# A four-stage vision block on eight cores: products per token tile, a whole MLP, and L1 joined in the spectrum

## The chip, the cores and the metric

The kernel runs on all eight cores of one Trainium2 chip. Each core takes one image of the batch of 8, 16 x 16 positions with 192 channels, in fp32, and no core talks to another. The metric is the device time of the slowest core, in microseconds (us). The engines are TensorE (PE in the rows; PEld is its weight load), VectorE (DVE), ScalarE (ACT), GpSimd (POOL) and SyncE (SP), whose queue issues most DMAs.

## What is computed

Four stages run one after the other on the same image:

```python
# L0 and L3: attention in 14x14 windows (image padded to 28x28), 12 heads of 16, then an MLP
y = layernorm(x) * g1 + b1
q, k, v = split(windows(pad(y)) @ qkv_w + qkv_b)
p = softmax(q * hd**-0.5 @ k.T + rel_h + rel_w)          # 196 keys in each window
x = x + unwindow(p @ v @ proj_w + proj_b)
x = x + gelu((layernorm(x) * g2 + b2) @ w1 + c1) @ w2 + c2   # 192 -> 768 -> 192
# L1: a bottleneck of 12 inner values
h = (layernorm(x) * gamma + beta) @ W1 + b1
x = x + (h * sigmoid(1.702 * h)) @ W2 + b2
# L2: two block-diagonal complex layers in the 2-D Fourier spectrum
s = rfft2(x, ortho)
o = softshrink(layer2(relu(layer1(s))), 0.01)
x = x + irfft2(o, ortho)
```

## The kernel before

The 256 positions (tokens) of an image lie in two token tiles of 128 partitions, `x_res[:, t, :]`, t = 0 and 1. All four stages read and update `x_res` in SBUF. Each engine's program is written out by hand and runs strictly in its written order; semaphores tie the engines together. `_pe`, `_dve`, `_act` and `_pool` functions are one engine's part of a step.

`Norm` (from L204) is a layer norm with the turning of its result into channel rows: VectorE takes mean and variance of a tile (`moments_dve`), ScalarE the square root (`std_act`), VectorE the reciprocal and the normalisation (`rstd_dve`, `normalise_dve`), TensorE turns the tile in two transposes (`transposes_pe`), and ScalarE and VectorE save one half of the channels each, with gain and bias, into `xnT` (`save_act`, `save_dve`). In some norms the reciprocal root is a power on GpSimd (`shifted_dve`, `rstd_pool`).

- **Front of L0 and of L3** (`front_pe`, `front_act`, `front_dve`). TensorE turns both tiles, waits until both are saved, and makes two query products and one key product over all 256 tokens (L457). ScalarE loads the table of Exp between its saves of `xnT` and its copies of the queries (L896); the 32 products with the relative positions (L469) wait for both query copies and, in L0, for the eight DMAs of `rel_pos`, which SP's queue issues after the query and key weights. Then come values, scores and the softmax units. In L0 the border values (L920) wait for the value bias that GpSimd copies once a row of `along` has landed.
- **End of attention and MLP** (`save_outputs_dve`, `mlp_pe`, `mlp_act`, `mlp_dve`). VectorE scales the last outputs in one instruction over 256 tokens (L818), the projection (L636) follows, and VectorE adds it tile by tile (L863). The MLP follows a list of steps (L62): hidden slices 0 and 1 for tile 0, then for tile 1, then slices 2 to 5 over both. So TensorE starts (L705) once tile 0 is saved, and ScalarE loads Gelu's table ahead of its save of tile 0. The second product (L695) follows two steps behind, over three banks.
- **L1** (`bottleneck`). Seven idle products (`keep_warm`, products of a zeroed tile that nobody reads, L192) stand ahead of the turning. The inner product has the 12 columns of W1 as its stationary operand and 256 tokens moving (L1003); ScalarE takes the sigmoid (L1017), VectorE the gated product (L1029), TensorE multiplies by W2 (L1008), and VectorE adds both tiles into `x_res` (L1034).
- **L2** (`fourier`). Only then the forward transform of `x_res`, four products of 288 columns (L1081), ScalarE's copies (L1109), the two mixing layers (L1062 to L1065, L1113, L1119), the shrink on VectorE, transposes, the inverse transform into PSUM (L1101), and VectorE's add (L1138), followed by the moments of L3's first norm.

## Time and profile before

| quantity | value |
|---|---|
| three runs | 124.49, 124.98, 125.02 us; median 124.98 us |
| the profiled execution's own time | 124.08 us |
| its span, slowest core | 122.3 us (all cores 122.0 to 122.3 us) |
| TensorE busy | 113.3 us, 93% of the span (weight loads 92.7 us) |
| ScalarE, VectorE, GpSimd busy | 75.6 us, 66.5 us, 39.6 us |
| granted TensorE clock | full (9 tenths or more) in all 40 slices |

The span runs from the first to the last instruction of the slowest core; the time of an execution also has what lies around it, here 1.8 us. A fp32 product shows as two records on TensorE, a transpose as one; "x8" in a row of products is four products. Ends of matmuls are modelled, so the start of the one who waits tells more than the end of a product. TensorE's busy time holds the idle products too.

### The profile page before, as it was taken

Reading aid. Unit: us, or ns where it says so; the run is one execution under the profiler, and the core shown is the slowest. Engines: PE = TensorE matmul, PEld = TensorE weight load, DVE = VectorE, ACT = ScalarE, POOL = GpSimd, SP = SyncE. Lnnn points to the kernel's source line nnn. Section 1 sums busy time; section 2 is a strip of 40 time slices with the busy share of each in tenths; the row PEclk is TensorE's granted clock in tenths of the full one; section 3 lists DMA queues with packets and bytes.
Section 4 is the critical chain, followed back from the end, with each engine's and each line's share of the span. In section 5 each row is a group of like instructions: output and inputs, shape, how many; then the busy total and the mean of one; then the engine's idle time right before and its main releaser. Section 6 shows DMA issues by size and latency. Waiting matters only on the chain.

```text
span 122.3 us, 3392 instructions; the slowest of 8 cores (122.0 to 122.3 us)
## 1 busy us (share of the span) xinstructions
PE 113.3 (93%) x1320; PEld 92.7 (76%) x1320; DVE 66.5 (54%) x180; ACT 75.6 (62%) x238; POOL 39.6 (32%) x105
## 2 busy tenths in 40 slices
PE   6999999899999689998999999999999999968991
PEld 6977997575768579894778998898766576857980
DVE  5655377789764730078403482527878885563011
ACT  4187299999775644443546018829999976575330
POOL 8699705034510187038400003550105251010000
PEclk9999999999999999999999999999999999999999
DMA  3627789200068921279000000000000000000001
GB/s 93 114 43 125 169 160 217 79 5 0 10 113 145 255 78 22 41 169 279 10 0 0 5 0 0 0 5 0 3 0 5 0 5 3 5 0 0 0 0 64
DMA packets 6691, 6.80 MB, mean 56 GB/s; under 512 B 722, under 2 KB 5970, under 8 KB 6676
## 3 DMA queue, kind: packets, MB, share of 16 engines
q1 hardware_dynamic: 6532, 6.49, 23.9%
q8 instruction: 10, 0.16, 0.5%
q10 hardware_dynamic: 144, 0.10, 0.3%
q14 instruction: 5, 0.04, 0.1%
HBM read 6.39 MB, written 0.20 MB: 54 GB/s over the span
## 4 chain that ended last, share of the span: by engine, by line
PE 57%; ACT 17%; SPq 6%; DVE 6%; DMA 6%; issue 3%; POOL 2%; ACTq 0%; POOLq 0%
PE ps L705 9%; ACT probs L929 8%; PE ps L572 7%; SPq L197 6%; PE ps L695 6%; DMA vectors_along_channels<-in_along 6%; PE ps L192 5%; PE ps L598 4%; PE ps L535 4%; PE ps L457 2%; PE ps L552 2%; ACT L202 2%; PE ps L636 2%; PE ps L1101 2%; PE ps L1081 2%
## 5 line engine op out<-in xcount | busy, mean ns | idle before, releaser
L929 ACT ACTIVATE probs<-ps,neg_max 112x196 f32<-112x196 f32 (+1 forms) x64 | 26.7, 454 | 0.5 <-DVE neg_max L768 0.5
L192 PE MATMUL ps<-idle_operand 128*128 128x128 f32 x122 | 18.7, 304 | 1.0 <-DVE idle_operand L1260 1.0
L768 DVE TENSOR_REDUCE neg_max<-ps 112x2 f32<-112x392 f32 (+1 forms) x32 | 16.7, 560 | 4.6 <-PE ps L535 3.3
L192 PEld LDWEIGHTS ps<-idle_operand 128*128 128x128 f32 x122 | 17.2, 217 | 1.7 <-DVE idle_operand L1260 1.0
L572 PE MATMUL ps<-constants_and_vectors,probs 112*98 112x112 f32 (+1 forms) x128 | 17.0, 268 | 0.5 <-ACT probsT L377 0.5
L572 PEld LDWEIGHTS ps<-constants_and_vectors,probs 112*98 112x98 f32 (+1 forms) x128 | 12.1, 127 | 5.1 <-issue 3.5
L929 ACT ACTIVATION_READ_ACCUMULATOR probs<-ps,neg_max 112x1 f32 (+1 forms) x64 | 15.1, 236 | 0.0
L705 PE MATMUL ps<-xnT,L_w 96*128 96x128 f32 (+1 forms) x64 | 13.1, 332 | 1.9 <-ACT xnT L266 1.9
L952 ACT ACTIVATE hT<-ps,constants_and_vectors 128x128 f32<-128x128 f32 (+1 forms) x16 | 6.7, 421 | 10.8 <-PE ps L705 10.6
L705 PEld LDWEIGHTS ps<-xnT,L_w 96*128 96x128 f32 x64 | 10.0, 190 | 3.2 <-ACT xnT L266 2.8
L202 ACT ACT_TABLE_LOAD x9 | 11.5, 1283 | 1.3 <-PEq L1341 1.2
L377 DVE COPY probsT<-ps 98x448 f32<-98x448 f32 (+1 forms) x16 | 9.9, 632 | 1.4 <-PE ps L572 1.4
L535 PE MATMUL ps<-k_pair,q_pair 64*112 64x196 f32 x96 | 10.5, 344 | 0.0
L695 PE MATMUL ps<-L_w,hT 128*128 128x192 f32 x48 | 10.1, 330 | 0.0
L884 DVE TENSOR_TENSOR x_res<-x_res,ps 128x192 f32<-128x192 f32 x4 | 1.4, 355 | 15.4 <-PE ps L695 15.4
L377 ACT COPY probsT<-ps 98x448 f32<-98x448 f32 (+1 forms) x16 | 8.8, 559 | 1.4 <-PE ps L572 1.3
L535 PEld LDWEIGHTS ps<-k_pair,q_pair 64*112 64x112 f32 x96 | 7.4, 172 | 2.4 <-issue 1.5
L773 POOL TENSOR_SCALAR probs<-probs,border_inv 128x196 f32<-128x196 f32 x8 | 7.2, 902 | 6.3 <-DVE border_inv L778 6.0
L695 PEld LDWEIGHTS ps<-L_w,hT 128*128 128x128 f32 x48 | 8.1, 190 | 0.8 <-ACT hT L952 0.4
L244 POOL TENSOR_TENSOR L_ln_rstd<-L_ln_std,exponent 128x1 f32<-128x1 f32 x4 | 2.3, 580 | 18.6 <-DVE L_ln_std L239 18.6
L389 POOL COPY k_pair<-constants_and_vectors 32x1176 f32<-32x1176 f32 (+1 forms) x8 | 7.3, 918 | 2.0 <-DVE x_n L249 1.7
L732 DVE SCALAR_TENSOR_TENSOR q_pair<-ps,constants_and_vectors,q_pair 128x256 f32<-128x256 f32 x12 | 5.2, 478 | 4.4 <-PE ps L506 4.4
(114 smaller groups left out, 185.1 us busy)
## 6 DMA issues: line engine op xcount, KB each, us to landing
L_w<-in_L_conv_mlp_w SPq DMA_DIRECT2D x4, 576.0 KB, 7.7
k_pair<-in_key_onehot SPq DMA_DIRECT2D x6, 98.0 KB, 3.5
L_rel_pos<-in_L_rel_pos SPq DMA_DIRECT2D x16, 24.5 KB, 2.4
L_w_qkv<-in_L_qkv SPq DMA_DIRECT2D x2, 192.0 KB
L_w_proj<-in_L_proj SPq DMA_DIRECT2D x2, 192.0 KB, 5.0
...
```

The source lines that it names most:

```text
L192: nc.tensor.matmul(ps[:, bank, 0:128], idle[:, :], idle[:, :], start=True, stop=True)
L197: queue.dma_start(dst, src).then_inc(done, 16)
L202: nc.scalar.activation(unused[:, n:n + 1], epsilon[:, 0:1], function)
L377: copy(probsT[:, u, 0:cols], PT[u][:, 0:cols]).then_inc(pt_saved[by_vector(u)], 1)
L389: nc.gpsimd.tensor_copy(k_pair[rows, slots, 1:WINDOWS, :].rearrange("c s w k -> c s (w k)"), k_bias[rows, 0:n].rearrange("c (s o) -> c s o ...
L535: mm = nc.tensor.matmul(S[bank][0:QHALF, t, :], q_pair[rows, par, slot, QHALF * t:QHALF * t + QHALF], k_pair[rows, slot, 0, :], start=True ...
L572: mm = nc.tensor.transpose(PT[u][:, at:at + q], probs[0:q, u % RING, t, HALF * k:HALF * k + HALF], start[0:q, 0:q])
L695: return nc.tensor.matmul(ps[:, Y_BANKS[t], 0:C], hT[:, f, 128 * t:128 * t + 128], w2[:, f, :], start=f == 0, stop=f == FT - 1, skip_group ...
L705: mm = nc.tensor.matmul(ps[:, H_BANKS[step % 3], 0:n], w1[:, k, 128 * f:128 * f + 128], xnT[0:CH, k, 128 * tiles[0]:128 * tiles[0] + n], s ...
L768: nc.vector.tensor_reduce(neg_max[0:rows, u % RING, :], S[s_bank(u)][0:rows, :, :], AXX, ALU.max, negate=True).then_inc(max_done, 1)
L773: op(probs[:, u % RING, t, :], probs[:, u % RING, t, :], border_inv[:, u % RING, t:t + 1], None, ALU.mult).then_inc(border_ready[t], 1)
L929: ex = nc.scalar.activation(probs[0:rows, u % RING, t, :], S[s_bank(u)][0:rows, t, :], ACT.Exp, bias=neg_max[0:rows, u % RING, t:t + 1], a ...
```

## The change

Six things change.

1. **Fronts.** The query and key products are made per token tile: the two query products of tile 0 as soon as tile 0 is saved, then the transposes of tile 1, the key product of tile 0, and all three of tile 1. In L3 tile 0 is normalised before tile 1 is added, and the table of Exp is loaded between ScalarE's two saves; in L0 it comes after both.
2. **One relative-position DMA of L0** goes from SP's queue to ScalarE's, ahead of the square roots.
3. **The last outputs** of an attention are scaled in two halves, and the projection of tile 0 waits for its half alone.
4. **The MLP whole.** Both tiles are normalised (square roots on ScalarE, reciprocals on VectorE) and saved before the first product; all six hidden slices run over 256 tokens, and Gelu's table is loaded after both saves.
5. **L1 joins in the spectrum.** The forward transform of x, before L1's addition, is made where the seven idle products stood. The inner product has tokens as stationary operand and 12 moving columns, b1 as a row of the weights; the gated values get a column of ones. Their own transform (13 rows of 288) is saved, multiplied by W2 with b2 as a 13th row, and added to the transform of x in PSUM. The inner values, turned, times W2 open the sum of the inverse transform, so L1's output reaches `x_res` in L2's add.
6. **Idle products**: nine become three ahead of L3, five become seven ahead of the MLP's norm, and those in L1 and L2 go or shrink.

```diff
-STEPS = [(0, (0,)), (1, (0,)), (0, (1,)), (1, (1,))] + [(f, (0, 1)) for f in range(2, FT)]
...
             def front_pe(pe):
...
-                keep_warm(2 if first else 3, REL_BANKS[1])
-                N1.wait_saved(pe)
+                N1.transposes_pe(pe, 0)
+                keep_warm(2, REL_BANKS[1])
+                N1.wait_saved(pe, 0)
                 pe.wait_ge(ones_set, 2)
                 pe.wait_ge(q_loaded, 16 * len(q_loads))
...
+                products = [(Q_BANKS[0], 0, q_product), (Q_BANKS[1], 128, q_product), (K_BANK, 256, k_product)]
+                for t in range(TILES):
+                    for n, (bank, at, done) in enumerate(products):
+                        if n == 2:
+                            pe.wait_ge(k_loaded, 16 * len(k_loads))
+                            if t == 0:
+                                N1.transposes_pe(pe, 1)
+                        tokens = slice(128 * t, 128 * t + 128)
+                        for k in range(2):
+                            mm = nc.tensor.matmul(ps[:, bank, tokens], w_qkv[0:CH + 1 - k, k, at:at + 128],
+                                                  xnT[0:CH + 1 - k, k, tokens], start=k == 0, stop=k == 1,
+                                                  skip_group_check=True)
+                        if t == TILES - 1:
+                            mm.then_inc(done, 1)
+                    if t == 0:
+                        N1.wait_saved(pe, 1)
...
             def mlp_pe(pe):
                 pe.wait_ge(o_saved, OUTS)
                 projection(pe, 0, 1).then_inc(proj_done, 1)
+                pe.wait_ge(o_saved, OUTS + 1)
                 pe.wait_ge(corner_saved, 2)
                 projection(pe, 1, 1).then_inc(proj_done, 1)
-                keep_warm(5, IDLE_BANKS[0])
...
+                keep_warm(7, IDLE_BANKS[0])
+                for t in range(TILES):
+                    N2.transposes_pe(pe, t)
                 keep_warm(2, IDLE_BANKS[1])
-                N2.wait_saved(pe, 0)
+                N2.wait_saved(pe)
                 pe.wait_ge(mlp_loaded, 16 * len(mlp_loads))
                 def second_product(f, t):
                     return nc.tensor.matmul(ps[:, Y_BANKS[t], 0:C], hT[:, f, 128 * t:128 * t + 128], w2[:, f, :],
...
-                        N2.wait_saved(pe, 1)
...
+                                            start=f == 0, stop=f == FT - 1)
+                for f in range(FT):
+                    if f >= 3:
+                        pe.wait_ge(h_saved, f - 2)
                     for k in range(2):
...
+                        mm = nc.tensor.matmul(ps[:, H_BANKS[f % 3], 0:TOK], w1[:, k, 128 * f:128 * f + 128],
+                                              xnT[0:CH, k, :], start=k == 0, stop=k == 1)
                     mm.then_inc(h_product, 1)
...
+                    if f >= 2:
+                        pe.wait_ge(h_saved, f - 1)
+                        for t in range(TILES):
+                            if f < FT - 1:
+                                second_product(f - 2, t)
                 for t in range(TILES):
                     for f in range(FT - 3, FT):
...
+                        pe.wait_ge(h_saved, f + 1)
                         mm = second_product(f, t)
                     mm.then_inc(y_product, 1)
...
             def front_dve(dve):
                 if first:
-                    for t in range(TILES):
-                        dve.wait_ge(x_loaded[t], 16)
-                        N1.moments_dve(dve, t)
-                for t in range(TILES):
-                    N1.rstd_dve(dve, t)
-                    N1.normalise_dve(dve, t)
+                    dve.wait_ge(x_loaded[0], 16)
+                    N1.moments_dve(dve, 0)
+                    dve.wait_ge(x_loaded[1], 16)
+                    N1.moments_dve(dve, 1)
+                    N1.rstd_dve(dve, 0)
+                    N1.normalise_dve(dve, 0)
                 dve.wait_ge(start_loaded, 16)
-                N1.save_dve(dve)
+                if first:
+                    N1.rstd_dve(dve, 1)
+                    N1.normalise_dve(dve, 1)
+                    N1.save_dve(dve, [0])
+                else:
+                    N1.save_dve(dve, [0])
+                    N1.rstd_dve(dve, 1)
+                    N1.normalise_dve(dve, 1)
+                N1.save_dve(dve, [1])
...
+            def save_last_outputs_dve(dve):
+                dve.wait_ge(pv_done, OUTS)
+                dve.wait_ge(inv_copied, OUTS)
+                for t in range(TILES):
+                    at = slice(128 * t, 128 * t + 128)
+                    nc.vector.tensor_tensor(oT[:, OUTS - 1, at], ps[:, O_BANKS[OUTS - 1], at], inv_image[:, OUTS - 1, at],
+                                            ALU.mult).then_inc(o_saved, 1)
...
             def mlp_dve(dve, next_norm):
-                def attention_added(t):
+                for t in range(TILES):
                     dve.wait_ge(proj_done, t + 1)
                     nc.vector.tensor_tensor(x_res[:, t, :], x_res[:, t, :], ps[:, P_BANKS[t], 0:C], ALU.add
                                             ).then_inc(attn_added, 1)
-                attention_added(0)
-                dve.wait_ge(attn_added, 1)
-                N2.moments_dve(dve, 0)
-                attention_added(1)
-                N2.rstd_dve(dve, 0)
-                N2.normalise_dve(dve, 0)
-                dve.wait_ge(attn_added, 2)
-                N2.moments_dve(dve, 1)
-                N2.shifted_dve(dve, 1)
-                N2.save_dve(dve, [0])
-                N2.normalise_dve(dve, 1)
-                N2.save_dve(dve, [1])
+                    dve.wait_ge(attn_added, t + 1)
+                    N2.moments_dve(dve, t)
+                for t in range(TILES):
+                    N2.rstd_dve(dve, t)
+                    N2.normalise_dve(dve, t)
+                N2.save_dve(dve)
...
             def front_act(act):
-                N1.save_act(act)
-                load_table(ACT.Exp, 1 if first else 7)
+                N1.std_act(act, 0)
+                if first:
+                    N1.std_act(act, 1)
+                act.wait_ge(start_loaded, 16)
+                N1.save_act(act, [0])
+                if first:
+                    N1.save_act(act, [1])
+                    load_table(ACT.Exp, 1)
+                else:
+                    N1.std_act(act, 1)
+                    load_table(ACT.Exp, 7)
...
             def mlp_act(act):
+                N2.save_act(act)
                 load_table(ACT.Gelu, 3 if first else 9)
...
+                for f in range(FT):
+                    act.wait_ge(h_product, f + 1)
+                    nc.scalar.activation(hT[:, f, :], ps[:, H_BANKS[f % 3], 0:TOK], ACT.Gelu, bias=b1[:, f:f + 1]
+                                         ).then_inc(h_saved, 1)
...
+            def pe_part(pe, spectrum_of_x, dft):
+                spectrum_of_x(pe, 0)
+                spectrum_of_x(pe, 1, [0])
+                N.transposes_pe(pe, 0)
+                spectrum_of_x(pe, 1, [1])
+                N.transposes_pe(pe, 1)
+                keep_warm(2, G_BANK)
                 N.wait_saved(pe)
                 pe.wait_ge(loaded, 16 * len(loads))
+                for t in range(TILES):
+                    for k in range(2):
+                        mm = nc.tensor.matmul(hidden[:, t, :], xnT[0:CH + 1 - k, k, 128 * t:128 * t + 128],
+                                              w1[0:CH + 1 - k, k, :], start=k == 0, stop=k == 1, skip_group_check=True)
                 mm.then_inc(h_product, 1)
+                keep_warm(2, G_BANK)
                 pe.wait_ge(gated, 1)
                 for t in range(TILES):
+                    mm = nc.tensor.matmul(ps[0:HID + 1, G_BANK, 0:2 * MODES], hid[:, t, :], dft[:, t, :],
+                                          start=t == 0, stop=t == TILES - 1)
+                mm.then_inc(g_product, 1)
+                for t in range(TILES):
+                    mm = nc.tensor.transpose(ps[0:HID + 1, HT_BANK, 128 * t:128 * t + 128], hid[:, t, :], ident)
+                mm.then_inc(hid_turned, 1)
...
+                nc.scalar.activation(gate[:, :, :], hidden, ACT.Sigmoid, scale=SWISH).then_inc(sigmoid_done, 1)
                 load_table(ACT.Sqrt, 6)
...
+                nc.vector.memset(hid[:, :, HID:HID + 1], 1.0)
                 dve.wait_ge(sigmoid_done, 1)
+                nc.vector.tensor_tensor(hid[:, :, 0:HID], hidden, gate[:, :, :], ALU.mult).then_inc(gated, 1)
+                dve.wait_ge(g_product, 1)
+                nc.vector.tensor_copy(hid_spec[:, :], ps[0:HID + 1, G_BANK, 0:2 * MODES]).then_inc(g_saved, 1)
+                dve.wait_ge(hid_turned, 1)
+                nc.vector.tensor_copy(hidT[:, :], ps[0:HID + 1, HT_BANK, 0:TOK]).then_inc(hidT_saved, 1)
...
+            def add_to_spectrum(pe, c, dst):
+                pe.wait_ge(g_saved, 1)
+                return nc.tensor.matmul(dst, w2[:, c * CH:(c + 1) * CH], hid_spec[:, :], start=False, stop=True,
+                                        skip_group_check=True)
...
+            def spectrum_of_x(pe, t, parts=(0, 1)):
+                pe.wait_ge(loaded, 16 * len(loads))
+                pe.wait_ge(x_ready, t + 1)
+                for c in parts:
+                    nc.tensor.matmul(ps[0:CH, F_BANKS[c], 0:2 * MODES], x_res[:, t, c * CH:(c + 1) * CH], dft[:, t, :],
+                                     start=t == 0, stop=False, skip_group_check=True)
             def pe_part(pe):
-                pe.wait_ge(loaded, 16 * len(loads))
                 pe.wait_ge(negated, 1)
-                keep_warm(1, IDLE_BANK)
-                pe.wait_ge(y_before, TILES)
                 for c in range(2):
-                    for t in range(TILES):
-                        mm = nc.tensor.matmul(ps[0:CH, F_BANKS[c], 0:2 * MODES], x_res[:, t, c * CH:(c + 1) * CH],
-                                              dft[:, t, :], start=t == 0, stop=t == TILES - 1)
-                    mm.then_inc(f_mm, 1)
+                    add_to_spectrum(pe, c, ps[0:CH, F_BANKS[c], 0:2 * MODES]).then_inc(f_mm, 1)
...
-                    keep_warm(3, IDLE_BANK)
+                    if c == 0:
+                        pe.wait_ge(f_ev, 2)
+                        for t in range(TILES):
+                            add_to_image(pe, t, ps[:, Y_BANKS[t], 0:C])
+                    else:
+                        keep_warm(3, IDLE_BANK)
...
+                    if t == 0:
+                        next_norm.rstd_dve(dve, 0)
+                        next_norm.normalise_dve(dve, 0)
...
-                load(A0, "rel")
+                waits.append((A0["rel"][1], 16 * len(A0["rel"][0])))
+                issue(sp, A0["rel"][0][:7], A0["rel"][1])
...
-                keep_warm(9, 5)
+                keep_warm(3, 5)
...
+                act.wait_ge(A0["rel_pos_zeroed"], 2)
+                issue(act, A0["rel"][0][7:], A0["rel"][1])
```

ScalarE in the front of L0, from the square roots to the key copy. Before:

```order
L230 ACTIVATE L_ln_std<-L_ln_moments,epsilon 128x1 x2
L266 ACTIVATE xnT<-ps,constants_and_vectors 96x128 x2
L202 ACT_TABLE_LOAD
L202 ACTIVATE unused<-epsilon 128x1
L896 COPY qT<-ps 128x16x16 x2
L740 ACTIVATE q_pair<-qT,constants_and_vectors 128x256
L901 COPY kT<-ps 128x256
```

and in the changed kernel, where a DMA of the relative positions stands ahead:

```order
L196 DMA L_rel_pos<-in_L_rel_pos 16x2x196
L229 ACTIVATE L_ln_std<-L_ln_moments,epsilon 128x1 x2
L265 ACTIVATE xnT<-ps,constants_and_vectors 96x128 x2
L201 ACT_TABLE_LOAD
L201 ACTIVATE unused<-epsilon 128x1
L919 COPY qT<-ps 128x16x16 x2
L744 ACTIVATE q_pair<-qT,constants_and_vectors 128x256
L924 COPY kT<-ps 128x256
```

The order of saves, table load and copies is the same; what moves is the second save, which now waits for transposes that TensorE makes after tile 0's query products.

ScalarE around the norm ahead of L0's MLP (`hT` is the Gelu output), before:

```order
L202 ACTIVATE unused<-epsilon 128x1
L230 ACTIVATE L_ln_std<-L_ln_moments,epsilon 128x1
L202 ACT_TABLE_LOAD
L202 ACTIVATE unused<-epsilon 128x1
L266 ACTIVATE xnT<-ps,constants_and_vectors 96x128
L952 ACTIVATE hT<-ps,constants_and_vectors 128x128 x2
L266 ACTIVATE xnT<-ps,constants_and_vectors 96x128
L952 ACTIVATE hT<-ps,constants_and_vectors 128x128 x2
L952 ACTIVATE hT<-ps,constants_and_vectors 128x256 x4
```

and in the change:

```order
L201 ACT_TABLE_LOAD
L201 ACTIVATE unused<-epsilon 128x1
L229 ACTIVATE L_ln_std<-L_ln_moments,epsilon 128x1 x2
L265 ACTIVATE xnT<-ps,constants_and_vectors 96x128 x2
L201 ACT_TABLE_LOAD
L201 ACTIVATE unused<-epsilon 128x1
L974 ACTIVATE hT<-ps,constants_and_vectors 128x256 x6
```

The second table load (Gelu's) moved from ahead of the first save to behind the second one, and two of the slices are no longer split by tile.

TensorE from the end of L0's MLP to the first mixing product (`idle_operand` rows are the idle products, `dft,x_res` the forward transform), before:

```order
L192 MATMUL ps<-idle_operand 128x128 x7
L259 MATMUL ps<-constants_and_vectors,x_n 96x128 x4
L192 MATMUL ps<-idle_operand 128x128 x2
L1003 MATMUL ps<-xnT,L_weights 12x256 x2
L192 MATMUL ps<-idle_operand 128x128 x4
L1008 MATMUL ps<-L_weights,L_hid 128x192 x2
L192 MATMUL ps<-idle_operand 128x128
L1081 MATMUL ps<-dft,x_res 96x288 x4
L1062 MATMUL ps<-spectrum,L_weights 96x288
```

and in the change:

```order
L1112 MATMUL ps<-dft,x_res 96x288 x3
L258 MATMUL ps<-constants_and_vectors,x_n 96x128 x2
L1112 MATMUL ps<-dft,x_res 96x288
L258 MATMUL ps<-constants_and_vectors,x_n 96x128 x2
L191 MATMUL ps<-idle_operand 128x128 x2
L1029 MATMUL ps<-L_weights,xnT 128x12 x4
L191 MATMUL ps<-idle_operand 128x128 x2
L1035 MATMUL ps<-dft,L_hid 13x288 x2
L1039 MATMUL ps<-constants_and_vectors,L_hid 13x128 x2
L1063 MATMUL ps<-L_hid_spectrum,L_weights 96x288 x2
L1096 MATMUL ps<-spectrum,L_weights 96x288
```

Three of the four forward products moved ahead of the first transposes and the fourth between them; behind the gate there now stand the inner values' transform, their transposes and two products with W2.

## Rows read from the trace of the kernel before

**Rows 1.** The page's chain that ended last: shares of the span by engine.
```profile
PE 57%; ACT 17%; SPq 6%; DVE 6%; DMA 6%; issue 3%; POOL 2%; ACTq 0%; POOLq 0%
```

**Rows 2.** Timeline of ScalarE in the front of L0: start us, duration us, engine, line, operation.
```profile
6.34 0.80 ACT L266 ACTIVATE xnT<-ps,constants_and_vectors 96x128 f32<-96x128 f32 x2 [1.68 <-PE ps L259]
7.16 1.28 ACT L202 ACT_TABLE_LOAD   x1
8.46 0.20 ACT L202 ACTIVATE unused<-epsilon 128x1 f32<-128x1 f32 x1
8.57 0.35 ACT L896 COPY qT<-ps 128x256 f32<-128x256 f32 x1
```

**Rows 3.** Timeline of TensorE in the front of L0.
```profile
7.20 2.87 PE L457 MATMUL ps<-xnT,L_w_qkv 97*128 97x256 f32 x12 [0.29 <-ACT xnT L266]
```

**Rows 4.** Timeline of TensorE's weight loads, the first relative-position product.
```profile
10.14 1.54 PEld L469 LDWEIGHTS ps<-L_rel_pos,qT 128*32 128x32 f32 x64 [0.48 <-DMA L_rel_pos<-in_L_rel_pos]
```

**Rows 5.** Chain of waits in order of time, 9 to 25 us: start us, us, what.
```profile
11.87 6.96 DMA vectors_along_channels<-in_along
```

**Rows 6.** Timeline of ScalarE, L0's border values.
```profile
20.24 0.98 ACT L920 COPY v_win<-ps 28x192 f32<-28x192 f32 x3 [0.16 <-POOL v_win L398]
```

**Rows 7.** Timeline of all engines, from L0's last outputs into its MLP.
```profile
38.26 0.42 DVE L818 TENSOR_TENSOR oT<-ps,inverse_image 128x256 f32<-128x256 f32 x1 [1.15 <-PE ps L598]
...
39.41 0.35 DVE L863 TENSOR_TENSOR x_res<-x_res,ps 128x192 f32<-128x192 f32 x1 [0.53 <-PE ps L636]
...
40.29 0.32 DVE L863 TENSOR_TENSOR x_res<-x_res,ps 128x192 f32<-128x192 f32 x1
...
41.37 0.42 PE L259 MATMUL ps<-constants_and_vectors,x_n 128*96 128x128 f32 x2 [0.56 <-DVE x_n L249]
...
42.62 1.16 PE L705 MATMUL ps<-xnT,L_w 96*128 96x128 f32 x8 [0.38 <-ACT xnT L266]
...
44.59 0.70 PE L705 MATMUL ps<-xnT,L_w 96*128 96x128 f32 x4 [0.59 <-ACT xnT L266]
```

**Rows 8.** Timeline of all engines, end of L0's MLP, L1 and the forward transform.
```profile
52.35 0.35 DVE L884 TENSOR_TENSOR x_res<-x_res,ps 128x192 f32<-128x192 f32 x1 [7.37 <-PE ps L695]
...
53.12 1.72 PE L192 MATMUL ps<-idle_operand 128*128 128x128 f32 x14
...
54.93 0.42 PE L259 MATMUL ps<-constants_and_vectors,x_n 128*96 128x128 f32 x2
...
55.75 0.42 PE L259 MATMUL ps<-constants_and_vectors,x_n 128*96 128x128 f32 x2 [0.40 <-DVE x_n L249]
...
56.72 1.03 PE L1003 MATMUL ps<-xnT,L_weights 96*12 96x256 f32 x4
...
57.85 0.47 ACT L1017 ACTIVATE L_hid<-ps,L_scaled_b 12x256 f32<-12x256 f32 x1 [1.19 <-PE ps L1003]
...
58.35 0.47 DVE L1029 SCALAR_TENSOR_TENSOR L_hid<-ps,constants_and_vectors,L_hid 12x256 f32<-12x256 f32 x1
...
58.87 0.91 PE L1008 MATMUL ps<-L_weights,L_hid 12*128 12x192 f32 x4
...
60.23 2.18 PE L1081 MATMUL ps<-dft,x_res 128*96 128x288 f32 x8
61.54 0.40 ACT L1109 COPY spectrum<-ps 96x288 f32<-96x288 f32 x1 [1.71 <-PE ps L1081]
```

**Rows 9.** Timeline of all engines, end of L2 and front of L3.
```profile
70.17 0.35 DVE L1138 TENSOR_TENSOR x_res<-x_res,ps 128x192 f32<-128x192 f32 x1 [1.33 <-PE ps L1101]
...
74.27 2.84 PE L457 MATMUL ps<-xnT,L_w_qkv 97*128 97x256 f32 x12
...
77.04 1.74 PE L469 MATMUL ps<-L_rel_pos,qT 128*32 128x112 f32 x64
```

**Rows 10.** Busy us by stretch: length, PE, PEld, DVE, ACT, POOL, PE clock, DMA.
```profile
42.00:45.00 3.00, 2.03 (x16) 1.60 (x15) 1.62 (x5) 1.63 (x6) 2.45 (x3) 1.00 0.54 145
60.00:66.00 6.00, 5.97 (x33) 4.50 (x33) 0.18 (x1) 2.70 (x8) 0.00 (x0) 1.00 0.00 0
```

121 lines of the change are left out of this document (34 added, 87 removed).

## The prediction

> **What bounds it now.** On the profile's page I read the chain that ended last first: TensorE holds 57% of it, ScalarE 17%, VectorE, DMA and SP's queue 6% each [rows 1]. No engine's busy share decides; the chain hops between engines at the seams, where TensorE waits for norms or runs idle products. So I read the timeline at each seam that the change touches, and look for the wait that ends last.
>
> In the front of L0 ScalarE saves both tiles by 7.14, loads Exp's table in 1.28 us and copies the queries from 8.57, 1.41 behind the start of the load [rows 2]. TensorE's six products take 7.20 to 10.07 [rows 3], and the relative-position products start at 10.14, where the wait is put down to a DMA [rows 4]. Later the chain passes through the DMA of `along` [rows 5], but ScalarE, which takes it over at 20.24, had then been idle only 0.16 us [rows 6]: the two end nearly together, and a late ScalarE has little slack.
>
> At the MLP TensorE starts on tile 0 at 42.62, 3.21 us after VectorE's first add at 39.41, and stands again before tile 1 until 44.59 [rows 7]. In L1 the chain is strictly serial: turning (54.93, 55.75), inner product 56.72, sigmoid 57.85, gate 58.35, W2 58.87, and only at 60.23 the transform of x, whose first half reaches ScalarE at 61.54 [rows 8]. L3's front runs from the add at 70.17 through products at 74.27 to 77.04 [rows 9].
>
> **Pace of TensorE.** The 12 records of 256 columns take 2.84 [rows 9]: 0.213 us a record, 0.43 a product, and 0.28 of tail until its reader starts. Of 128 columns a product takes 0.21, of 288 0.48 to 0.5 (8 records in 2.18 with the tail [rows 8]). A transpose pair to its reader is 0.46, the reader's save to the next product 0.51: together the 0.97 from 55.75 to 56.72 [rows 8].
>
> **1. L0's front: +0.61.** Tile 0's save starts at 6.34 and lasts 0.44 (half of the pair, with its overlap) [rows 2]. Products start at 6.84 instead of 7.20; four of 128 columns with 0.1 of start take them to 7.79. Only now tile 1 is turned: its save starts at 8.25, ends at 8.7, and behind it stands the table load. So the load runs 8.7 to 10.0 where it ran from 7.16, the query copies start at 10.13 and 10.5 and end at 10.87, and the relative products start at 10.9, 0.77 later than now. The DMAs that they waited for are no longer last: one of the eight issues moves to ScalarE ahead of its square roots, where its 1.68 of idle before the save [rows 2] hides it (without that cover its length would be added to the save), and SP's other seven and every issue behind them move up. The queries' delay passes through products, scores and maxima to ScalarE's exponentials; of 0.77, the 0.16 of idle at 20.24 is absorbed [rows 6]: 0.61. Bounds: 0.3 (tile 1's save starts right behind tile 0's) and 0.9 (no slack absorbed, products 0.1 later). An earlier `along` can't help, since ScalarE is now last.
>
> **2. The two MLPs: -0.66 each, -1.32.** Scaling 256 tokens takes 0.42, adding 192 0.35 [rows 7]: some 0.0011 a column, so a half takes 0.28 and the projection of tile 0 starts 0.14 earlier (bounds 0 and 0.2). Tile 1's half and the corner end some 0.15 later than now, but VectorE's second add comes 0.88 behind the first anyway [rows 7]. From the second add to the transposes I take the first tile's own path, 1.96 (39.41 to 41.37 [rows 7]), and 0.97 to the product: 0.88 + 1.96 + 0.97 = 3.81 against 3.21. Less the 0.14 won by the split, TensorE starts 0.46 later. In return it stops nowhere: from 42.62 to 44.59 it now does four products of 128 columns, 0.85, so 1.12 goes; the work behind is the same, since four 128-column products of a slice are two of 256. Net 0.66. What could bind instead is Gelu's table: loaded after the second save (ending near 43.0) it allows the first Gelu at 44.4, while three banks let TensorE run three slices, to 45.8, before it needs that Gelu; with a width like the sigmoid's 0.47 [rows 8] it is done at 44.9. Slack 0.9. Bounds 0.4 and 0.8. L3's MLP has the same spans.
>
> **3. L1: -0.62.** The seven idle products (14 records, 1.72 [rows 8]) are the cover of the transform of x: three of its four products, 1.5, run from 53.1 to 54.6, before the first transposes at 54.93; the fourth, 0.5, fits between the pairs, 0.82 apart. I cost it at nothing; were it late, tile 1's transposes would slip by 0.1 to 0.2. The inner product now has 128 stationary columns and 12 moving, eight records that are nearly all weight load. No row shows that. Above: an idle record with equal weights and 128 moving takes 0.12 [rows 8], so 0.98; below: 64 records of 32 stationary columns take 1.74 [rows 9], 0.027 each, so 0.22. I take 0.09 each, 0.72, nearer the row with equal weights, against 0.85 now. Sigmoid on 24 columns instead of 256: between the 0.20 of a one-column activation [rows 2] and 0.47; I take 0.30. The gate: 0.20 instead of 0.47 (24 columns off the 0.0011 slope). The inner values' transform thus starts at 58.30 instead of W2's 58.87. It takes what the first two products take now until ScalarE's copy, 1.31 [rows 8], then VectorE's copy of 288 columns 0.45 and 0.05, then one product less, 0.81: ScalarE copies at 60.92 instead of 61.54. Bounds of the term 0.3 and 1.1. Behind it the four mixings stay; the two products with the turned inner values take the place of three idle ones, 0.66 for 0.72.
>
> On this weight load the Trainium skill speaks against the change ("TensorE: Matmul & The Clock Gate", section LDWEIGHTS): a load costs its columns over 1.2 GHz however few columns move. By it the eight loads would cost an estimated 0.86, the term would be 0.48 and the sum 0.14 less; no row here shows it.
>
> **4. L3's front: -0.24.** Tile 0's transposes come at 72.13 (1.96 after 70.17), its save on VectorE waits behind tile 1's add and moments and ends at 73.3, where products start instead of 74.27. Four products with start, 0.95, then tile 1's transposes at 74.27, 0.97 more to 75.24, two query products and tail to 76.37, a copy of 0.37, and the relative products start at 76.8 instead of 77.04 [rows 9]. The table load fits between ScalarE's saves here. Bounds 0 and 0.5. Fewer idle products cost nothing while the clock holds.
>
> **Sum.** +0.61 - 1.32 - 0.62 - 0.24 = -1.57 us, against the profiled execution's 124.08 us: 122.5. Its own time lies 0.9 under the median of 124.98, so against the median the forecast is 123.4 us, 1.2% less.
>
> **Rivals.**
> - **The whole MLP wins nothing (0.14).** If Gelu's late table or the second tile's norm takes the 0.66 back at both places, 0.25 remains: 124.7. For it: ScalarE's path behind the saves is 1.41 longer. Against: the slack of 0.9.
> - **L1 doesn't shorten (0.08).** Weight loads at the upper end, small activations no shorter and three new hops between engines eat the term: 124.0.
> - **L0's front costs nothing (0.07).** If the relative positions' DMA, not the copies, still decides and comes 0.6 earlier: 122.8.
> - **The clock falls in L1 (0.05), the case on the other side.** From 56.7 to 61.3 TensorE's work thins out to some 60%, with a wait of 0.5 for VectorE's copy of the spectrum and eight records of almost pure loading. If the granted clock drops from 2.4 to 1.2 GHz there, the mixings behind, near 4 of the 5.97 busy us from 60 to 66 [rows 10], take up to twice as long: +4.0, 127.4. It decides if the clock has fallen by 61.3. Against: from 42 to 45 TensorE was busy 2.03 of 3.00 and kept the full clock [rows 10].
> - **A table load costs double (0.02).** If a load that follows work cost its 1.28 twice, both fronts would lose 1.28 and each MLP 0.4 beyond its slack of 0.9, 3.4 in all: 126.8. The rows speak against it: right behind a save, copies start 1.41 after the load began [rows 2]. The Trainium skill ("ScalarE: Activation LUTs", section What ACT_TABLE_LOAD costs) counts a drain of about 1380 ns beside the load for every switch; the trace disagrees.
> - **The edits cancel within noise (0.04)**: the front at 0.9, the rest at their poorer ends (0.8, 0.3, 0): 124.8.
>
> The forecast has the remaining 0.60.
>
> **Numbers.** A measurement of this kernel tells from no change what exceeds some 0.5%, 0.62 us; the forecast is clearly beyond it. Faster takes the forecast, L1's and the front's case and a fifth of the MLP's: 0.78. Same takes the rest of the MLP's and the cancelling: 0.15. Slower is clock and table: 0.07. The range goes from 122.3, where the front is free and the other terms stand halfway to their better ends (123.41 - 0.61 - 0.52), to 124.8, which holds the MLP's rival; the two slow cases stay outside.
>
> **What would show it.** In the changed profile: relative products of L0 starting near 10.9 behind a query copy, not a DMA; ScalarE's border values about 0.6 later; TensorE without a gap from its first MLP product to the last, and 8.6 us from there to the add; ScalarE's first spectrum copy 8.6 after the MLP's add instead of 9.19; L3's relative products 6.6 instead of 6.87 after L2's first add. Wrong would be: a granted clock under full near 57 to 66 us, TensorE waiting for a Gelu, or products of 12 columns that take over 1 us.

## The result: 123.12 us against 125.0

The changed kernel took 123.12 us, median of 4 runs (123.05 to 123.74), beside 125.0 us for the kernel before (124.49 to 125.29): a ratio of 0.9865, with a 95% interval of 0.9819 to 0.991. The forecast was 123.4 with a range of 122.3 to 124.8. Each kernel now and then has an execution in which half of the chip runs slower or which lies over 1.5% above its fastest; the times, intervals and ratios below leave these out.

The profiled execution took 123.14 us; its slowest core is core 2 with a span of 121.3 us, the others lie between 120.3 and 120.8. The page's chain that ended last, by engine, against [rows 1]:

```profile
PE 57%; ACT 12%; DVE 10%; DMA 7%; SPq 6%; issue 4%; POOL 1%; ACTq 0%; POOLq 0%
```

ScalarE has given up 5 points of the chain, VectorE has taken 4. The two chains are of different cores (7 before, 2 here), so the seams are compared one by one.

**L0's front.** ScalarE's timeline on core 2, and the first relative-position products of TensorE, against [rows 2, 4]:

```profile
5.76 0.46 ACT L265 ACTIVATE xnT<-ps,constants_and_vectors 96x128 f32<-96x128 f32 x1 [1.14 <-PE ps L258]
7.69 0.45 ACT L265 ACTIVATE xnT<-ps,constants_and_vectors 96x128 f32<-96x128 f32 x1 [1.47 <-PE ps L258]
8.16 1.28 ACT L201 ACT_TABLE_LOAD   x1
...
9.56 0.63 ACT L919 COPY qT<-ps 128x256 f32<-128x256 f32 x2
...
10.33 1.41 PE L475 MATMUL ps<-L_rel_pos,qT 128*32 128x112 f32 x49 [0.52 <-ACT qT L919]
```

The products now wait for the query copy and not for a DMA, 4.57 us behind the first save (10.33 - 5.76). The prediction had 4.56 (10.9 - 6.34).

**The MLP of L0.** Timeline of core 2, against [rows 7]; the last line is the add that ends the MLP:

```profile
39.12 1.57 PE L642 MATMUL ps<-L_w_proj,oT 128*128 128x192 f32 x8
39.25 0.49 DVE L838 TENSOR_TENSOR oT<-ps,inverse_image 128x128 f32<-128x128 f32 x2 [1.10 <-PE ps L604]
40.40 0.35 DVE L883 TENSOR_TENSOR x_res<-x_res,ps 128x192 f32<-128x192 f32 x1 [0.46 <-PE ps L642]
...
44.15 1.28 ACT L201 ACT_TABLE_LOAD   x1
44.19 2.86 PE L710 MATMUL ps<-xnT,L_w 96*128 96x256 f32 x12
...
45.56 0.46 ACT L974 ACTIVATE hT<-ps,constants_and_vectors 128x256 f32<-128x256 f32 x1
...
52.79 0.35 DVE L897 TENSOR_TENSOR x_res<-x_res,ps 128x192 f32<-128x192 f32 x1 [8.17 <-PE ps L703]
```

TensorE starts 3.79 behind the first add and stops nowhere; the add that ends the MLP follows at 52.79, 8.60 after 44.19, where it took 9.73 before (52.35 - 42.62). The first Gelu (L974) is early enough for TensorE.

**L1 and L3's front.** Timeline of core 2, against [rows 8, 9]:

```profile
53.57 1.62 PE L1112 MATMUL ps<-dft,x_res 128*96 128x288 f32 x6
...
56.46 0.61 PE L191 MATMUL ps<-idle_operand 128*128 128x128 f32 x4
57.16 0.97 PEld L1029 LDWEIGHTS ps<-L_weights,xnT 97*128 97x128 f32 x8 [0.29 <-ACT xnT L265]
58.08 0.69 PE L191 MATMUL ps<-idle_operand 128*128 128x128 f32 x4
58.26 0.19 ACT L1046 ACTIVATE L_gate<-ps 128x24 f32<-128x24 f32 x1 [1.15 <-PE ps L1029]
58.49 0.18 DVE L1055 TENSOR_TENSOR L_hid<-ps,L_gate 128x24 f32<-128x24 f32 x1 [1.41 <-ACT L_gate L1046]
58.72 1.14 PE L1035 MATMUL ps<-dft,L_hid 128*13 128x288 f32 x4
59.90 0.45 DVE L1057 COPY L_hid_spectrum<-ps 13x288 f32<-13x288 f32 x1 [1.23 <-PE ps L1035]
61.28 0.82 ACT L1149 COPY spectrum<-ps 96x288 f32<-96x288 f32 x2 [1.31 <-PE ps L1063]
...
69.87 0.35 DVE L1178 TENSOR_TENSOR x_res<-x_res,ps 128x192 f32<-128x192 f32 x1 [1.34 <-PE ps L1141]
73.06 1.13 PE L459 MATMUL ps<-xnT,L_w_qkv 97*128 97x128 f32 x8 [0.36 <-ACT xnT L265]
74.25 2.33 PE L459 MATMUL ps<-xnT,L_w_qkv 97*128 97x128 f32 x16
75.72 0.82 ACT L919 COPY qT<-ps 128x256 f32<-128x256 f32 x2 [0.82 <-PE ps L459]
76.69 1.55 PE L475 MATMUL ps<-L_rel_pos,qT 128*32 128x112 f32 x56
```

The first spectrum copy comes 8.49 behind the MLP's add (61.28 - 52.79) instead of 9.19.

**All cores at once.** One core's start-up moves everything behind it, so the kernels are compared by stages, each from the start of one named instruction to the start of another. The table holds medians over the eight cores of the profiled execution (us). L0: from 0 to the attention's first residual add, before that to the first relative-position product. MLPs: from that add to the MLP's first add. L1: from there to ScalarE's first spectrum copy. L2: to its first add. Front: from there to L3's first relative-position product. Attention: from there to L3's first residual add. End: start of the last MLP's first add.

| kernel | L0 rel. | L0 add | MLP 0 | L1 | L2 | front | attention | MLP 3 | end |
|---|---|---|---|---|---|---|---|---|---|
| before | 10.21 | 39.16 | 12.94 | 9.18 | 8.63 | 6.87 | 28.90 | 12.94 | 118.62 |
| the change | 10.46 | 39.49 | 12.39 | 8.49 | 8.59 | 6.82 | 28.89 | 12.39 | 117.05 |
| difference | +0.25 | +0.33 | -0.55 | -0.69 | -0.04 | -0.05 | -0.01 | -0.55 | -1.57 |

### The profile page after: what moved, and what is told of

It is laid out like the page before. It is cut to its first block, busy times and chain, and to the rows that moved or that the text cites. A ratio compares the mean times of both kernels' runs of the same rounds, so it can differ in the third digit from the quotient of the medians.

```text
span 121.3 us, 3376 instructions; the slowest of 8 cores (120.3 to 121.3 us)
## 1 busy us (share of the span) xinstructions
PE 111.9 (92%) x1310; PEld 90.5 (75%) x1310; DVE 64.8 (53%) x181; ACT 74.8 (62%) x235; POOL 38.5 (32%) x103
## 3 DMA queue, kind: packets, MB, share of 16 engines
q1 hardware_dynamic: 6470, 6.37, 24.0%
## 4 chain that ended last, share of the span: by engine, by line
PE 57%; ACT 12%; DVE 10%; DMA 7%; SPq 6%; issue 4%; POOL 1%; ACTq 0%; POOLq 0%
PE ps L710 9%; PE ps L578 7%; DMA vectors_along_channels<-in_along 7%; SPq L196 6%; PE ps L703 6%; ACT probs L952 5%; PE ps L541 5%; PE ps L604 4%; PE ps L512 3%; PE ps L558 2%; DVE L_ln_stats L222 2%; PE ps L642 2%; ACT xnT L265 2%; DVE x_n L248 2%; PE ps L1096 2%
## 5 line engine op out<-in xcount | busy, mean ns | idle before, releaser
L191 PE MATMUL ps<-idle_operand 128*128 128x128 f32 x90 | 13.9, 304 | 1.0 <-DVE idle_operand L1301 1.0
L191 PEld LDWEIGHTS ps<-idle_operand 128*128 128x128 f32 x90 | 12.8, 217 | 1.0 <-DVE idle_operand L1301 1.0
L710 PE MATMUL ps<-xnT,L_w 96*128 96x256 f32 x48 | 11.9, 383 | 0.2
L974 ACT ACTIVATE hT<-ps,constants_and_vectors 128x256 f32<-128x256 f32 x12 | 5.6, 470 | 7.5 <-PE ps L710 7.5
L710 PEld LDWEIGHTS ps<-xnT,L_w 96*128 96x128 f32 x48 | 8.8, 190 | 1.4 <-ACT xnT L265 0.6
L703 PE MATMUL ps<-L_w,hT 128*128 128x192 f32 x48 | 9.5, 330 | 0.0
L265 ACT ACTIVATE xnT<-ps,constants_and_vectors 96x128 f32<-96x128 f32 x10 | 4.5, 454 | 7.7 <-PE ps L258 7.7
L229 ACT ACTIVATE L_ln_std<-L_ln_moments,epsilon 128x1 f32<-128x1 f32 x8 | 2.2, 292 | 9.8 <-DVE L_ln_moments L224 9.8
```

What stands on the lines that cost most here:

```text
L191: nc.tensor.matmul(ps[:, bank, 0:128], idle[:, :], idle[:, :], start=True, stop=True)
L703: return nc.tensor.matmul(ps[:, Y_BANKS[t], 0:C], hT[:, f, 128 * t:128 * t + 128], w2[:, f, :], start=f == 0, stop=f == FT - 1)
L710: mm = nc.tensor.matmul(ps[:, H_BANKS[f % 3], 0:TOK], w1[:, k, 128 * f:128 * f + 128], xnT[0:CH, k, :], start=k == 0, stop=k == 1)
```

## The experiments

The ratios are against runs of the kernel before on the same chip, whose medians lie between 124.9 and 125.1 us. The change itself was measured apart from them, and many of their intervals overlap its own (0.9819 to 0.991), so what an edit does is read from the stages.

**1. The MLPs alone.** The kernel before, with N2 and the MLP of both blocks in the change's form, without the split of the output's copy:

```
-                keep_warm(5, IDLE_BANKS[0])
-                N2.transposes_pe(pe, 0)
+                keep_warm(7, IDLE_BANKS[0])
+                for t in range(TILES):
+                    N2.transposes_pe(pe, t)
...
-                for step, (f, tiles) in enumerate(STEPS):
+                for f in range(FT):
```

> The kernel before with the whole MLP alone (both tiles normalised and saved first, Gelu's table behind the saves, seven idle products; the last outputs still scaled in one instruction). Theory: TensorE starts 0.6 us later and runs 1.13 us less, so 0.55 us less at each MLP, both at the first y add (12.4 us behind the first attention add instead of 12.94): about 1.1 us less in all, ratio 0.991. Rival (Gelu's late table takes the gain back): ratio 1.000, and a TensorE that waits for a Gelu.

123.67 us, ratio 0.9888 (0.9849 to 0.9927). Both MLPs take 12.39, and all other stages behind L0 what they took before (L0's add is at 39.34, with the row `along` late on two cores). The 0.55 belongs to this edit.

**2. L1 alone.** The kernel before with L1 and the spectrum in the change's form:

```
-                B["pe"](pe)
+                B["pe"](pe, F["spectrum_of_x"], F["dft"])
```

> The kernel before with L1's join in the spectrum alone. Theory: from the first MLP add to ScalarE's first spectrum copy 8.5 us instead of 9.19, nothing else moves: 0.7 us less, ratio 0.994. Rival (the transform of x is not covered, or the granted clock falls): the stretch is 9.2 us or longer, ratio 1.000 or above.

124.3 us, 0.9922 (0.9892 to 0.9952). L1 takes 8.48, L2 8.59, the rest is as before: -0.70 and -0.04 belong to it.

**3. The fronts as before.** The change with the queries' products over both tiles again, in L0 and L3, all eight relative-position DMAs on SP's queue, and nine idle products ahead of L3 instead of three (two pieces of the edit):

```
+                for t in range(TILES):
+                    N1.transposes_pe(pe, t)
...
-                keep_warm(3, 5)
+                keep_warm(9, 5)
```

> The changed kernel with both fronts, the DMA of the relative positions and the idle products ahead of L3 as before. Theory (the traces): L0's front costs 0.3 us and L3's gains 0.05 us, so this kernel is 0.25 us faster than the change, ratio to before 0.985. Rival (the prediction's sizes, +0.61 and -0.24): 0.37 us faster than the change. Second rival: the L0 front costs nothing, then this one is slower than the change by 0.05 us or more. L0's relative products should start at 10.1 to 10.5 us again, behind the DMA.

123.68 us, 0.9883 (0.9859 to 0.9907). L0's median add is back at 39.20, L3's front at 6.87: against the change's one profiled execution the fronts cost 0.29 and win 0.05, in the medians of the cores. The time did not show it: two cores had `along` late, with their border values at 21.14 and 21.61 and the last add at 118.03 and 118.56, and the slowest core sets the time. All executions on this chip show the same two sides. The median core's span averages 120.4 us here and 120.8 in experiment 4, which has the change's fronts; the slowest core's averages 121.9 here and 121.2 there. With the eighth DMA back on SP's queue the row `along` is issued at 11.86 to 12.00, where the change issues it at 11.23 to 11.88. L3's attention took 29.06 here instead of 28.89, on all eight cores alike; seven cores of experiment 8 show the same, and its cause stays open.

**4. The output copied whole.** The change without the split:

```
-                pe.wait_ge(o_saved, OUTS + 1)
...
-                save_last_outputs_dve(dve)
-                dve.wait_ge(o_saved, OUTS + 1)
+                save_outputs_dve(dve, 1)
+                dve.wait_ge(o_saved, 2)
```

> The changed kernel with the last outputs scaled in one instruction. Theory: TensorE is busy with the projections of outputs 0 for both tiles when the half arrives, so the split wins nothing; the first attention add stays 1.15 us behind the start of the scaling, and the ratio is the change's. Rival (the prediction): 0.14 us later at each attention, 0.28 us in all.

122.96 us, 0.9828 (0.9803 to 0.9852). From TensorE's first projection to the add it is 1.28 both ways (38.73 to 40.01 here, 39.12 to 40.40 in the change), and every stage behind L0 stands as in the change. L0's median add, 39.85, is later than the change's since the first saves came later in this execution (6.18 against 5.89, medians of the cores). The split wins nothing.

**5. Both products of tile 0 first.** The change with the projections in another order:

```
                 projection(pe, 0, 0)
-                pe.wait_ge(corner_saved, 1)
-                projection(pe, 1, 0)
...
                 projection(pe, 0, 1).then_inc(proj_done, 1)
+                pe.wait_ge(corner_saved, 1)
+                projection(pe, 1, 0)
```

> The change, with the attention's projections in the order (0,0), (0,1), (1,0), (1,1) instead of (0,0), (1,0), (0,1), (1,1), so that both products of the first token tile stand ahead of the second tile's. Theory (the split of the output copy wins nothing because TensorE is still busy with the first half's product of the second tile, until 39.8 us, when the copy of the first tile's second half has long been there): here the first addition comes 0.2 us earlier behind the output's copy, in both attentions, 1.15 to about 0.95 us, and the time 0.3 to 0.4 us earlier, ratio 0.983. Rival (the copy itself ends last): the first addition stays at 1.15 us and the ratio at the change's 0.986.

122.59 us, 0.9815 (0.9776 to 0.9855). Timeline of core 2:

```profile
38.94 0.49 DVE L838 TENSOR_TENSOR oT<-ps,inverse_image 128x128 f32<-128x128 f32 x2 [1.16 <-PE ps L604]
39.92 0.35 DVE L883 TENSOR_TENSOR x_res<-x_res,ps 128x192 f32<-128x192 f32 x1 [0.28 <-PE ps L642]
```

The add comes 0.98 behind the copy instead of 1.15, and L3's attention takes 28.71 instead of 28.89. What made the split worthless was TensorE, busy with the second tile's product of the first half, as the theory had it.

**6. L0's table load between the saves.**

```
                 if first:
-                    N1.save_act(act, [1])
                     load_table(ACT.Exp, 1)
+                    N1.save_act(act, [1])
```

> The change, with L0's table load on ScalarE between the two copies of the transposed tiles instead of behind both. Theory (what holds L0's relative products in the change is the chain on ScalarE: second copy, table load 1.28 us, query copy): the load lies in the 1.47 us that ScalarE waits for the second tile's transposes, the query copy follows the second tile's products, and the relative products begin 4.1 us behind the first copy or with the DMA of their table, near 10.1 us, instead of 4.57 us behind it; the first attention's addition comes 0.2 to 0.4 us earlier in the median of the cores, ratio 0.983 to 0.986. Rival (the later part of this front hides it: value windows, border values and their DMA end last): the relative products are earlier and the first addition is not.

122.66 us, 0.9817 (0.9777 to 0.9856). ScalarE on core 0:

```profile
6.28 0.45 ACT L265 ACTIVATE xnT<-ps,constants_and_vectors 96x128 f32<-96x128 f32 x1 [1.66 <-PE ps L258]
6.75 1.28 ACT L201 ACT_TABLE_LOAD   x1
...
8.21 0.45 ACT L265 ACTIVATE xnT<-ps,constants_and_vectors 96x128 f32<-96x128 f32 x1
9.48 0.82 ACT L919 COPY qT<-ps 128x256 f32<-128x256 f32 x2 [0.82 <-PE ps L459]
```

The query copy now waits for TensorE, and the relative-position products start at 10.45, 4.17 behind the first save instead of 4.57. But the median add stayed at 39.48, since the first saves themselves came later in this execution (6.37 against 5.89, medians of the cores). The 0.4 is shown as a piece of the path. That it reaches the time was left to experiment 11.

**7. `along` first on SyncE's queue.**

```
+                sp.dma_start(along[:, 0:1, :], a["along"][0:1].partition_broadcast(128)).then_inc(along_loaded[0], 16)
                 load(A0, "v")
...
-                sp.dma_start(along[:, 0:1, :], a["along"][0:1].partition_broadcast(128)).then_inc(along_loaded[0], 16)
```

> The change, with the DMA of the row `along` issued on SyncE's queue ahead of the loads of the value weights instead of behind them. Theory (the slowest core of each execution is one whose row along lands late, at 19.5 to 20.3 us, and holds its border values and the first addition by up to 1.0 us): all cores have the border values within 0.3 us of one another, the slowest core comes to the median, 0.4 to 1.0 us less, ratio 0.979 to 0.983. Rival (the lateness is that of the DMA itself or of GpSimd, wherever it is issued): the spread between the cores stays, ratio 0.986.

127.97 us, 1.024 (1.0175 to 1.0305): both theories missed. TensorE of core 0, then its stretches (columns as in [rows 10]):

```profile
14.97 1.57 PE L485 MATMUL ps<-L_w_qkv,x_win 97*98 97x192 f32 x4 [2.97 <-DMA L_w_qkv<-in_L_qkv]
16.34 1.92 PE L512 MATMUL ps<-constants_and_vectors,rel_by_token_rows 128*128 128x128 f32 x8
...
22.76 1.16 PE L512 MATMUL ps<-constants_and_vectors,rel_by_token_rows 128*128 128x128 f32 x8
```

```profile
12.00:14.00 2.00, 0.01 (x2) 0.00 (x0) 0.81 (x2) 1.04 (x3) 1.81 (x11) 1.00 0.79 128
14.00:16.00 2.00, 1.03 (x3) 0.98 (x4) 0.00 (x0) 0.00 (x0) 1.88 (x10) 0.64 0.97 281
16.00:18.00 2.00, 2.00 (x10) 1.98 (x9) 0.00 (x0) 0.00 (x0) 0.20 (x1) 0.50 0.99 258
...
22.00:24.00 2.00, 2.00 (x23) 1.75 (x20) 1.78 (x4) 1.73 (x8) 0.00 (x0) 1.00 0.06 18
```

The value weights, now issued behind the row, landed late; TensorE stood for 2.97 us and then worked for some 7 us at half its clock, eight records in 1.92 instead of 1.16. Core 1 waited only 0.64 for the same weights, kept the clock at 1.00 throughout, and has a span of 121.8 beside core 0's 126.2.

**8. The transform of x behind the inner product.**

```
-                spectrum_of_x(pe, 0)
-                spectrum_of_x(pe, 1, [0])
+                keep_warm(7, 2)
                 N.transposes_pe(pe, 0)
-                spectrum_of_x(pe, 1, [1])
...
-                keep_warm(2, G_BANK)
+                spectrum_of_x(pe, 0)
+                spectrum_of_x(pe, 1)
```

> The change, with the four transforms of x (8 records, 1.7 us) behind L1's inner product, between it and the transform of the inner values, instead of ahead of the transposes; seven idle products stand in their old place. Theory (in the change they cost nothing since they lie where TensorE waited for the norm): here they end about 1.7 us behind the inner product and the gated values are there 1.45 us behind its start, so the first spectrum copy comes 0.5 to 0.9 us later, 9.0 to 9.4 us behind the MLP's addition instead of 8.49, ratio about 0.992. Rival (in the change they delay the transposes by about as much as they save later): the transposes come earlier here and the spectrum copy stays within 0.2 us of 8.49.

124.47 us, 0.9968 (0.9944 to 0.9992). L1 takes 9.93, 1.44 more than in the change, beyond what either theory had. TensorE of core 4:

```profile
57.97 1.71 PEld L1111 LDWEIGHTS ps<-dft,x_res 128*96 128x96 f32 x8
58.00 2.16 PE L1111 MATMUL ps<-dft,x_res 128*96 128x288 f32 x8
...
60.09 1.14 PE L1034 MATMUL ps<-dft,L_hid 128*13 128x288 f32 x4
```

The expectation had counted the weight loads' 1.7 us; the products hold TensorE for 2.12 (57.97 to 60.09). The inner product starts 4.36 behind the MLP's add here and 4.38 in the change, so where the change puts the transforms they cost next to nothing, and this cover is worth 1.44, twice L1's whole gain.

**9. No idle products between L1 and L3's front.**

```
-                keep_warm(2, G_BANK)
...
-                keep_warm(2, G_BANK)
...
-                    else:
-                        keep_warm(3, IDLE_BANK)
...
-                keep_warm(2, IDLE_BANK)
...
-                keep_warm(3, 5)
```

> The change without any of its idle products between L1's transposes and L3's transposes (2 and 2 in L1, 3 and 2 in L2, 3 ahead of L3's front), so that TensorE's waits there stand uncovered. The theory behind the forecast (the clock holds at 1.00 in this stretch since TensorE is seldom idle for over 0.5 us there, with or without them): clock 1.00 on all cores, the stages of L1 to L3 within 0.05 us of the change's, ratio 0.985. Rival (the seam hangs by its idle products, and the clock falls to 0.50 once they are gone, as it did for some 5 us behind a wait of 2.97 us on core 0 of e7_along_first): clock below 0.99 on several cores, L1, L2 or the front of L3 longer by 1 us or more, ratio above 1.00.

129.02 us, 1.0361 (1.0312 to 1.041). The theory behind the forecast fell. Stretches of core 1 (columns as in [rows 10]), then its inverse transform and core 0's:

```profile
54.00:56.00 2.00, 1.82 (x9) 0.90 (x8) 1.49 (x6) 0.46 (x1) 1.02 (x3) 1.00 0.86 182
56.00:58.00 2.00, 1.33 (x10) 0.99 (x9) 0.53 (x3) 0.54 (x2) 1.94 (x2) 1.00 0.97 285
58.00:60.00 2.00, 1.46 (x6) 0.40 (x6) 0.62 (x3) 1.59 (x3) 1.58 (x3) 1.00 0.13 40
60.00:62.00 2.00, 1.85 (x5) 0.95 (x6) 0.34 (x2) 0.76 (x2) 0.00 (x0) 0.73 0.00 0
62.00:64.00 2.00, 2.00 (x7) 1.53 (x6) 0.00 (x0) 0.23 (x2) 0.00 (x0) 0.50 0.00 0
...
72.00:74.00 2.00, 2.00 (x7) 2.00 (x7) 0.36 (x2) 0.00 (x0) 0.00 (x0) 0.50 0.00 0
```

```profile
71.28 4.21 PE L1136 MATMUL ps<-spectrum_T,idft 96*128 96x192 f32 x12 [0.55 <-DVE spectrum_T L1168]
```

```profile
70.55 2.22 PE L1136 MATMUL ps<-spectrum_T,idft 96*128 96x192 f32 x12 [0.55 <-DVE spectrum_T L1168]
```

The clock fell on all eight cores between 58 and 62 us, and on four of them again from 70 to 72; L2 takes 12.67 on those four and 10.8 to 11.4 on the others, instead of 8.59. The second fall also lengthens L3's front, to 8.7 or 8.8 from 6.82. In the change TensorE is busy 1.90 and 2.00 of 2.00 us from 56 to 60:

```profile
56.00:58.00 2.00, 1.90 (x16) 1.52 (x14) 0.87 (x4) 0.74 (x2) 1.73 (x2) 1.00 1.03 244
58.00:60.00 2.00, 2.00 (x13) 0.98 (x12) 0.28 (x2) 1.68 (x3) 1.88 (x3) 1.00 0.64 188
```

Until 60 us the two kernels differ only by L1's four idle products (the two rows of L191 above), so the first fall is theirs. No single wait of TensorE in L1 was longer than 0.55.

**10. `along` second.** The row behind the value weights and ahead of `key_onehot`:

```
                 load(A0, "v")
+                sp.dma_start(along[:, 0:1, :], a["along"][0:1].partition_broadcast(128)).then_inc(along_loaded[0], 16)
...
-                sp.dma_start(along[:, 0:1, :], a["along"][0:1].partition_broadcast(128)).then_inc(along_loaded[0], 16)
```

> The change, with the row `along` issued on SyncE's queue behind the value weights and ahead of the six transfers of key_onehot. Theory, as mended by e7_along_first (the row of 96 KB to 128 partitions, ahead of the value weights, made them land 3 us later; behind them it cannot): the value products start as in the change, near 12.1 us, the row lands before 15 us on every core, the border values lie within 0.3 us of 9.9 us behind the relative products on all cores, and the time is 0.4 to 1 us below the change's unless key_onehot takes the row's place as what is late; ratio 0.979 to 0.983. Rival (what is issued there first takes the channel from what is issued behind it): the first attention units wait for k_pair and the time is the change's or above it, ratio 0.986 or more.

Six executions took between 123.08 and 127.72. The ratio of 0.991 (0.9847 to 0.9973) rests on the two lowest, 123.08 and 124.25; the other four took 126.1 or more, and all but the lowest had one or two cores whose granted clock was 0.986 or 0.973 over the span. That is the rival's case. In the profiled execution (127.72 us) the row is there by 15.9 on every core, and now `k_pair` is late. TensorE of core 2, whose granted clock was 0.50 from 20 to 24 us:

```profile
16.57 0.92 PE L541 MATMUL ps<-k_pair,q_pair 64*112 64x196 f32 x8 [1.13 <-DMA k_pair<-in_key_onehot]
18.95 1.65 PE L541 MATMUL ps<-k_pair,q_pair 64*112 64x196 f32 x8 [1.46 <-DMA k_pair<-in_key_onehot]
```

**11. The two gains together** (the edits of 5 and 6).

> The change with both edits that came out ahead when made alone: the projections of the first token tile first (e5_tile0_first) and L0's table load between its two copies (e6_table_between). If the two gains add (0.17 us in each attention, 0.4 us in L0's front): the first copy of the transposed tiles to the relative products 4.17 us, copy of the output to the first addition 0.98 us in both attentions, the median of the cores at 116.7 us for the last addition's first tile instead of 117.05, ratio 0.978 to 0.981. If the L0 front's gain is hidden by the start-up or by a late DMA: as e5_tile0_first, 0.9815.

122.37 us (122.17 to 123.06), 0.9816 (0.9781 to 0.9851): the lowest median of all, though not clear of experiments 5 and 6. The first save to the relative-position products is 4.16 (6.21 to 10.37 on core 0), copy to add 0.98, L3's attention 28.73, and the median end 116.59 instead of 117.05. By the stages the two gains add; the ratio cannot tell it from experiment 5 alone, nor from the change.

## Why the prediction was right, and where it was not

The time and its range came out, and the paths at the four seams were those forecast. One sentence, on `along`, failed, the split won nothing, and the sizes of L0's front, the MLPs and L3's front were off.

**L0's front (+0.61 forecast).** The path was as forecast, 4.57 against 4.56, with the copy in the DMA's place. What it costs depends on when a core's first save comes. In the kernel before, the relative-position products start between 10.11 and 10.48 on every core, though the first saves come anywhere from 5.50 to 6.63: where the save is early, TensorE waits for the DMA. In the change they follow the first save by 4.57 or 4.58 on all eight cores. The term was worked out on core 7 [rows 4], where TensorE did not wait; on core 6 it had waited 1.25 us for that DMA, and there the longer path only takes the wait's place.

The table's +0.25 at the products and +0.33 at the add are of an execution whose first saves came early (5.89, median of the cores). Experiments 4, 8 and 9 have the same front and their median add at 39.85, 39.61 and 40.05; experiments 1 to 3 have the old one, at 39.34, 39.19 and 39.20. With the two kernels themselves that is 39.73 against 39.20, so this edit costs some 0.5 us rather than 0.33, and the term was about 0.1 too large.

The sentence that an earlier `along` can't help since ScalarE is now last **failed on the core that decided**. On core 2 the chain runs through the row's DMA, and ScalarE stands 1.01 before its border values, where it stood 0.16 in [rows 6]. Its chain of waits, and ScalarE on its timeline:

```profile
11.88 7.99 DMA vectors_along_channels<-in_along
```

```profile
21.28 0.98 ACT L943 COPY v_win<-ps 28x192 f32<-28x192 f32 x3 [1.01 <-POOL v_win L397]
```

That core ends 0.92 behind the median (117.97 against 117.05). Experiments 7 and 10 show that the order on the queue only chooses what is late; the lateness was not cured. The traces show what goes with it. On SyncE's queue the issue of the row took 2.21 us on that core instead of 0.42, and 2.28 to 2.65 on the cores with late border values in experiments 1, 2, 3 and 11; in experiments 4 (core 4) and 9 (core 5) the six issues ahead of it took 5.17 and 4.51 together instead of 2.77. One core (0 of experiment 4) had such a long issue and no late border values. What makes one issue long in one execution stays open.

**The MLPs (-0.66 each).** -0.55 each. TensorE's start was 3.79 behind the add (forecast 3.81), the stretch shorter by 1.13 (forecast 1.12), and no Gelu was waited for. The step that failed is the split, 0.14: it won 0 (experiment 4), its lower bound, because the projections' order kept TensorE busy (experiment 5). The other 0.03, in the term's favour, are those two small differences.

**L1 (-0.62).** -0.69, with errors that cancel in part. The row of the eight loads is 0.97 long, and TensorE's next record starts 0.91 behind the first product (57.17 to 58.08), 0.11 each, where I took 0.09, 0.72 in all. The Trainium skill's rule ("TensorE: Matmul & The Clock Gate", section LDWEIGHTS), 0.86 by its columns, was nearer than mine, and the trace agrees with it within 0.05. The sigmoid started 1.09 behind the inner product (57.17 to 58.26) where the sum has 1.00, and it made up for that: the gate started 0.23 behind it and not 0.33 (0.30 and 0.03 of hop). From the inner product to the inner values' transform it was 1.55 (forecast 1.58), from there to the spectrum copy 2.56 (forecast 2.62). The transform of x was covered as said (experiment 8).

**L3's front (-0.24).** -0.05, and L2 another -0.04. Every step is there, each somewhat longer: the products start 3.19 behind the add (forecast 3.13), the second query copy ends 6.67 behind it (6.57), and TensorE needs 0.15 more to the relative-position products where I took 0.06. Nothing else went wrong, but a term of 0.24 was the difference of two paths of some 7 us, and 0.19 of small errors used it up.

**The sum.** By the median of the cores of the two profiled executions it is -1.57, the forecast's very figure, and that is luck: L0's front, 0.28 cheaper there than forecast, paid for 0.11 too much on each MLP and 0.19 on L3's front, less 0.07 and 0.04 too little on L1 and L2. With the 0.5 of L0's front over all executions the stages add up to some -1.4. The measured difference of the medians is -1.88 (125.0 to 123.12), and its interval, 1.1 to 2.3 us by the ratios, holds all three figures. The time goes by the slowest core, and how late that one is the stages of the median core do not hold.

**The rivals.** The clock held at 1.00 in the change. Experiment 9 shows that this rival hung on four idle products in L1: the fall is real, and its price was put too high. On the four cores whose clock fell once, L1 and L2 together take 2.8 to 3.0 us more than the change's 17.08, and not 4.0. The whole time rose by 5.9 us (129.02 - 123.12), with the second fall on the other four cores. The argument against it, a stretch with TensorE busy 2.03 of 3.00 us [rows 10], was no safeguard. The rival stayed away because the change keeps those products. The doubled table load did not come either: Gelu's first use starts at 45.56, 1.41 behind the start of its load at 44.15. Where the Trainium skill ("ScalarE: Activation LUTs", section What ACT_TABLE_LOAD costs) counts a drain beside the load, the trace again disagrees.
